# Softmax attention on one core: another order of scores, maxima matmuls and weighings on PE

**Trace summary.** One profiled execution on the slowest core, in us unless ns is written; L12 is line 12 of the kernel. 1 busy time (PEld: TensorE's weight loads), 2 busy tenths in 40 slices (PEclk: granted clock), 3 DMA queues, 4 the chain that ended last, 5 costly groups with the idle time before them and its releaser, 6 DMA issues. The chain is left out here.

```text
span 1866.7 us, 21571 instructions
## 1 busy us (share of the span) xinstructions
PE 1628.6 (87%) x7272; PEld 684.2 (37%) x7285; DVE 1353.9 (73%) x1951; ACT 837.3 (45%) x1493; POOL 222.5 (12%) x145
## 2 busy tenths in 40 slices
PE   6987589999999999999998888899994446589999
PEld 3433212222222222222221533366661112256665
DVE  5776788888888888888870686656657999745654
ACT  2433427767767667677677343322223000042222
POOL 2222300000000000000000022211101324301110
PEclk8998659999999999999999899899996777799999
DMA  6000410012001110011000000000000000000000
GB/s 169 3 0 1 123 29 8 15 27 40 8 10 31 27 21 6 27 27 23 2 1 2 1 0 0 0 1 1 0 1 0 0 1 0 1 1 6 6 6 6
DMA packets 32016, 29.42 MB, mean 16 GB/s; under 512 B 7788, under 2 KB 27032, under 8 KB 31928
## 3 DMA queue, kind: packets, MB, share of 16 engines
q1 hardware_dynamic: 31928, 28.31, 6.1%
HBM read 22.13 MB, written 4.19 MB: 14 GB/s over the span
## 5 line engine op out<-in xcount | busy, mean ns | idle before, releaser
L1382 DVE TENSOR_REDUCE mx<-ps 128x1 f32<-128x1024 f32 x512 | 604.5, 1220 | 134.2 <-PE ps L1269 130.8
L1269 PE MATMUL ps<-k,q 72*128 72x512 bf16 x1024 | 401.9, 407 | 26.7 <-PEq L967 14.9
L1304 PE MATMUL ps<-q,k 84*128 84x512 bf16 x1024 | 344.4, 382 | 14.6 <-ACT xn L1359 11.7
L1359 ACT ACTIVATE xT<-ps 128x512 f32<-128x512 f32 x512 | 265.2, 601 | 149.6 <-PE ps L1304 149.6
L1359 ACT ACTIVATE xn<-ps 128x512 f32<-128x512 f32 x512 | 266.2, 601 | 102.5 <-PE ps L1304 102.5
L1269 PEld LDWEIGHTS ps<-k,q 72*128 72x128 bf16 x1024 | 109.6, 115 | 333.0 <-DVE mx L1382 184.4
L854 ACT ACTIVATE silu<-ps 128x512 f32<-128x512 f32 x144 | 85.3, 596 | 265.2 <-PE ps L827 261.9
L1304 PEld LDWEIGHTS ps<-q,k 84*128 84x128 bf16 x1024 | 102.5, 102 | 171.1 <-ACT xn L1359 63.4
L889 DVE TENSOR_TENSOR hid<-ps,silu 128x512 f32<-128x512 f32 x144 | 97.8, 689 | 91.1 <-PE ps L831 89.4
L827 PE MATMUL ps<-xT,ew 128*128 (+1 forms) x288 | 151.0, 606 | 6.5 <-PEq L1750 4.8
L817 PEld LDWEIGHTS ps<-ew,hid 128*128 128x128 f32 x1152 | 138.7, 192 | 30.6 <-issue 29.9
(11 more groups left out here) (238 smaller groups left out, 1686.4 us busy)
## 6 DMA issues: line engine op xcount, KB each, us to landing
k<-k_parts SPq DMA_DIRECT2D x90, 64.0 KB
q<-q_parts SPq DMA_DIRECT2D x144, 32.0 KB
k<-k_parts SPq DMA_DIRECT2D x108, 32.0 KB
ew<-in_L_ffn_w_dram SPq DMA_DIRECT2D x2, 1024.0 KB
wraw<-in_L_ffn_w_dram SPq DMA_DIRECT2D x3, 512.0 KB, 6.8
q_parts<-part SPq DMA_DIRECT2D x4, 384.0 KB, 4.3
k_parts<-part SPq DMA_DIRECT2D x4, 384.0 KB, 2.6
v<-values SPq DMA_DIRECT2D x8, 144.0 KB, 5.0
```

The costliest lines, as they stand in the source:

```text
L1269: mm = nc.tensor.matmul(m.ps[:, S1B[i % 4], :], queries, k1[:, h, kc * CHUNK:(kc + 1) * CHUNK], start=True, stop=True)
L1304: nc.tensor.matmul(m.ps[:, S2_BANK[s], :], k2[:, h, kt * P:(kt + 1) * P], q[:, qc, h, :], start=True, stop=True).then_inc(s2_ready, 1)
L1359: nc.scalar.activation(ex[kt % P_RING][:, h, :], m.ps[:, S2_BANK[s], :], ACT.Exp).then_inc(exped, 1)
L1382: nc.vector.reduce_max(mx[:, h, qt, kc:kc + 1], m.ps[:, 2 * (i % 2):2 * (i % 2) + 2, :], AX.XY)\
```

**Old kernel.**

| what | value |
|---|---|
| median of 3 runs (lowest, highest) | 1872.74 us (1870.85, 1875.92) |
| the profiled execution's own time | 1868.55 us |
| its span | 1866.7 us |
| PE busy | 1628.6 us (87%) |
| DVE busy | 1353.9 us (73%) |
| ACT busy | 837.3 us (45%) |
| line 1382, DVE maxima, 512 | 604.5 us |
| line 1269, first-pass matmuls, 1024 | 401.9 us |
| line 1304, scores, 1024 | 344.4 us |
| line 1359, exponentials, 1024 | 531.4 us in two rows (265.2 and 266.2) |
| line 1283, weighings, 2048 matmuls | 268.6 us in two rows (134.7 and 133.9) |
| 500 to 600 us: PE, DVE, ACT busy | 97.97, 82.64, 70.94 us |
| granted PE clock, 300 to 1000 us | 1.00 |

**Reference program.**

```python
qkv = jnp.einsum('bsd,ed->bse', x, qkv_w) + qkv_b
qkv = qkv.reshape(b, s, 3, H, HD)                    # s = 2048, H = 16, HD = 8
q, k, v = (jnp.transpose(qkv[:, :, i], (0, 2, 1, 3)) for i in range(3))
scores = jnp.einsum('bhqe,bhke->bhqk', q, k) * scale
attn = jax.nn.softmax(scores, axis=-1)
out = jnp.einsum('bhqk,bhke->bhqe', attn, v)
```

**Change tried.** PE's order within a turn becomes: one score, a pair of first-pass matmuls, three scores, another pair, the weighing of this same turn. Scores run three steps ahead of the turn across unit borders, and the banks of the scores rotate by the step's number over the whole stage, so that the irregular last step goes. First-pass matmuls go in pairs in 32 slots per unit; `LEAD` and `HOLE` are counted in slots (8 and 1), where they were counted in steps (12 and 3). ACT copies a unit's output after the third exponential of the next unit rather than the fourth. The numbers of instructions stay.

```diff
@@ -33,8 +33,8 @@
 ROWS = PARTS * PARTS * HD
 ROWS_M = ROWS + PARTS * GH
 VC = HD + 1
-LEAD = 12
-HOLE = 3
+LEAD = 8
+HOLE = 1
 PART_RING = 4
 P_RING = 2
 
@@ -1117,12 +1117,9 @@
         neg_turned = m.sb("neg_turned", [P, 32, TPC], BF16, stack=stack)
         S1B, S2B, AVB = [0, 1, 2, 3], [4, 5, 6], 7
 
-        S2_BANK = [S2B[s % 3] for s in range(STEPS - 1)] + [S2B[1]]
-        S2_SINCE = [next(d for d in range(1, STEPS) if S2_BANK[s - d] == S2_BANK[s]) for s in range(STEPS)]
-
-
-        done = [max(0, (k + 1 - HOLE) * STEPS // (STEPS - HOLE)) for k in range(-1, STEPS)]
-        S1_IN = [range(done[k], done[k + 1]) for k in range(STEPS)]
+        SLOTS = 2 * TILES
+        done = [max(0, (k + 1 - HOLE) * PAIRS // (SLOTS - HOLE)) for k in range(-1, SLOTS)]
+        S1_IN = [range(done[k], done[k + 1]) for k in range(SLOTS)]
         block = stack.enter_context(nc.Block())
 
 
@@ -1250,33 +1247,50 @@
 
         @block.tensor
         def _(pe):
-            def first_pass(g, qc, i):
-
-                h, qt, kc = i // (TPC * CHUNKS), i // CHUNKS % TPC, i % CHUNKS
-
-                if i == 0 and qc > 0:
-                    pe.wait_ge(q_loaded[qc], DMAS_Q * (g + 1))
-                elif i == 0 and not (isinstance(g, int) and g == 0):
-                    pe.wait_ge(q_loaded[qc], DMAS_Q * g)
-                if qc == 0 and i % (TPC * CHUNKS) == 0 and not (isinstance(g, int) and g == 0):
+            def first_pass(u, i):
+
+                g, qc = u // CHUNKS, u % CHUNKS
+                h, qt = 2 * i // (TPC * CHUNKS), 2 * i // CHUNKS % TPC
+                if i == 0 and u > 0:
+                    pe.wait_ge(q_loaded[qc], DMAS_Q * (g + 1 if qc > 0 else g))
+                if qc == 0 and g > 0 and 2 * i % (TPC * CHUNKS) == 0:
                     pe.wait_ge(k1_loaded[h], DMAS_K * g)
-
-                if i % 2 == 0 and not (isinstance(g, int) and g == 0 and qc == 0 and i < len(S1B)):
-                    pe.wait_ge(s1_used, (g * CHUNKS + qc) * PAIRS + (i // 2 - 1))
-
-
+                if u > 0 or i >= 2:
+                    pe.wait_ge(s1_used, u * PAIRS + i - 1)
                 queries = q[0:ROWS, qc, h, :].rearrange("r (p t) -> r t p", t=TPC)[:, qt, :]
-                mm = nc.tensor.matmul(m.ps[:, S1B[i % 4], :], queries,
-                                      k1[:, h, kc * CHUNK:(kc + 1) * CHUNK], start=True, stop=True)
-                if i % 2 == 1:
-                    mm.then_inc(s1_ready, 1)
-
-            def weigh(g, qc, kt, first=False):
-
-                u = g * CHUNKS + qc
+                for kc in (2 * i % CHUNKS, 2 * i % CHUNKS + 1):
+                    mm = nc.tensor.matmul(m.ps[:, S1B[2 * (i % 2) + kc % 2], :], queries,
+                                          k1[:, h, kc * CHUNK:(kc + 1) * CHUNK], start=True, stop=True)
+                mm.then_inc(s1_ready, 1)
+
+            def ahead(u, slot):
+
+                v = u + 1 + (slot + LEAD) // SLOTS
+                if v < UNITS:
+                    for i in S1_IN[(slot + LEAD) % SLOTS]:
+                        first_pass(v, i)
+
+            def score(n):
+
+                if n >= UNITS * STEPS:
+                    return
+                u, s = n // STEPS, n % STEPS
+                g, qc, kt, h = u // CHUNKS, u % CHUNKS, s // GH, s % GH
+                if s == 0:
+                    pe.wait_ge(max_loaded, DMAS_M * (u + 1))
+                if qc == 0 and h == 0 and kt % (TILES // 2) == 0:
+                    pe.wait_ge(k2_loaded[kt // (TILES // 2)], DMAS_K * (g + 1))
+                if n >= len(S2B):
+                    pe.wait_ge(exped, n - len(S2B) + 1)
+                nc.tensor.matmul(m.ps[:, S2B[n % len(S2B)], :], k2[:, h, kt * P:(kt + 1) * P], q[:, qc, h, :],
+                                 start=True, stop=True).then_inc(s2_ready, 1)
+
+            def weigh(u, kt):
+
+                g, qc = u // CHUNKS, u % CHUNKS
                 if qc == 0 and kt % (TILES // 2) == 0:
                     pe.wait_ge(v_loaded[kt // (TILES // 2)], 16 * (g + 1))
-                if kt == 0 and not first:
+                if kt == 0 and u > 0:
                     pe.wait_ge(out_stored, u)
                 pe.wait_ge(exped, u * STEPS + (kt + 1) * GH)
                 for h in range(GH):
@@ -1285,60 +1299,23 @@
                                             skip_group_check=True)
                 last.then_inc(av_done, 1)
 
-            def unit(g, qc, last, first=False):
-
-                u = g * CHUNKS + qc
-                after = [(g, qc + 1), (g, qc + 2)]
-                after = [(a, b) if b < CHUNKS else (a + 1, b - CHUNKS) for a, b in after]
-
-                def ahead(s):
-                    if last and (qc == CHUNKS - 1 or (qc == CHUNKS - 2 and s + LEAD >= STEPS)):
-                        return
-                    for i in S1_IN[(s + LEAD) % STEPS]:
-                        first_pass(*after[(s + LEAD) // STEPS], i)
-
-                def score(s):
-                    kt, h = s // GH, s % GH
-                    if not (first and s < len(S2B)):
-                        pe.wait_ge(exped, u * STEPS + (s - S2_SINCE[s] + 1))
-                    nc.tensor.matmul(m.ps[:, S2_BANK[s], :], k2[:, h, kt * P:(kt + 1) * P], q[:, qc, h, :],
-                                     start=True, stop=True).then_inc(s2_ready, 1)
-
-                pe.wait_ge(max_loaded, DMAS_M * (u + 1))
+            nc.tensor.matmul(m.ps[:, AVB, :], zeros[:, 0:P], zeros[:, :], start=True, stop=True)
+            for i in range(PAIRS):
+                first_pass(0, i)
+            for i in range(S1_IN[LEAD].start):
+                first_pass(1, i)
+            for n in range(len(S2B)):
+                score(n)
+            for u in range(UNITS):
                 for kt in range(TILES):
-                    if qc == 0 and kt % (TILES // 2) == 0:
-                        pe.wait_ge(k2_loaded[kt // (TILES // 2)], DMAS_K * (g + 1))
-                    s = kt * GH
-                    score(s)
-                    score(s + 1)
-                    ahead(s)
-                    score(s + 2)
-                    ahead(s + 1)
-                    score(s + 3)
-                    ahead(s + 2)
-                    if kt >= 1:
-                        weigh(g, qc, kt - 1, first)
-                    elif qc >= 1:
-                        weigh(g, qc - 1, TILES - 1)
-                    elif not first:
-                        weigh(g - 1, CHUNKS - 1, TILES - 1)
-                    ahead(s + 3)
-
-
-            nc.tensor.matmul(m.ps[:, AVB, :], zeros[:, 0:P], zeros[:, :], start=True, stop=True)
-            for i in range(STEPS):
-                first_pass(0, 0, i)
-            for i in range(S1_IN[LEAD].start):
-                first_pass(0, 1, i)
-            unit(0, 0, False, True)
-            for qc in range(1, CHUNKS):
-                unit(0, qc, False)
-            for g in range(1, GROUPS - 1):
-                for qc in range(CHUNKS):
-                    unit(g, qc, False)
-            for qc in range(CHUNKS):
-                unit(GROUPS - 1, qc, True)
-            weigh(GROUPS - 1, CHUNKS - 1, TILES - 1)
+                    n = u * STEPS + kt * GH
+                    score(n + 3)
+                    ahead(u, 2 * kt)
+                    score(n + 4)
+                    score(n + 5)
+                    score(n + 6)
+                    ahead(u, 2 * kt + 1)
+                    weigh(u, kt)
 
         @block.scalar
         def _(act):
@@ -1348,29 +1325,20 @@
                 nc.scalar.activation(outs[:, bass.ts(u, 1), :].rearrange("p u t -> p (u t)"), m.ps[:, AVB, :],
                                      ACT.Copy).then_inc(out_stored, 1)
 
-            def unit(g, qc, last, first=False):
-                u = g * CHUNKS + qc
-                for kt in range(TILES):
-                    for h in range(GH):
-                        s = kt * GH + h
-                        act.wait_ge(s2_ready, u * STEPS + (s + 1))
-                        if h == 0 and not (first and kt < P_RING):
-                            act.wait_ge(av_done, u * TILES + (kt - P_RING + 1))
-                        nc.scalar.activation(ex[kt % P_RING][:, h, :], m.ps[:, S2_BANK[s], :], ACT.Exp).then_inc(exped, 1)
-                    if kt == 0 and not first:
-                        store_out(u - 1)
-
             low = 64
             nc.scalar.activation(k2[low:ROWS_M, :, :], own_row[low:ROWS_M, :].unsqueeze(2).to_broadcast([ROWS_M - low, GH, T]),
                                  ACT.Copy).then_inc(ones_stored, 1)
-            unit(0, 0, False, True)
-            for qc in range(1, CHUNKS):
-                unit(0, qc, False)
-            for g in range(1, GROUPS - 1):
-                for qc in range(CHUNKS):
-                    unit(g, qc, False)
-            for qc in range(CHUNKS):
-                unit(GROUPS - 1, qc, True)
+            for u in range(UNITS):
+                for kt in range(TILES):
+                    for h in range(GH):
```

(8 more changed lines are left out.)

**After the run.** The edit saved 1.5% of the run time.

The kernel after takes 1844.78 us (median of 4 runs, 1840.17 to 1850.54), beside 1871.99 us for the kernel before (median of 4): ratio 0.9852, 95% interval 0.9821 to 0.9884, that is 27.2 us less. The predicted time was 1857 us and the range 1837 to 1872 us. The profiled execution took 1840.17 us, with a span of 1838.4 us.

What follows compares the result with a forecast made beforehand. It took PE's work, 2.84 us a turn, to bound the loop; 45.4 us plus 1.2 us of waits made a unit of 46.6, 18 us saved over 15 units, less 2 us for the prelude: 1857 us, range 1837 to 1872.

Steps and rivals of the forecast that it cites:

- PE sets the pace, a good turn is its floor of 2.84 us, and waits make up the rest of 2.99 us: In the loop, PE has no idle row in good turns of 2.84 us; a unit averages 2.99 us because other turns wait.
- the sum: Per unit with maxima: 45.4 us at PE's floor plus 1.2 us of remaining waits, giving 46.6 us.
- The share of 1.05 us for the weighing: Within PE's good turn of 2.84 us: 1.05 us for a weighing, the rest eight bf16 matmuls of 0.22 us each.
- The long turns wait for DVE's maxima: In the loop before the change, turns beyond 2.84 us wait on PE for DVE's maxima, as before the matmul at 566.96.
- pairs spaced over the turn needn't wait for DVE: In steady turns, DVE needs 2.36 us for two maxima, so pairs spaced over the turn shouldn't wait.
- One cause for the 2.4 us a unit that were to be had: Per unit of 16 turns, at most 47.83 - 16 x 2.84 = 2.4 us could be gained, all from waits for DVE's maxima.
- The ring of score, exponential, pair and weighing closes in 2.82 us, just under the floor: ACT's ring in the new order: 2.38 us without maxima, plus 0.44 for a pair, giving 2.82, under PE's 2.84.
- The feared way to 1901 us: In the loop, pairs and exponentials fall into step, every turn waits at 3.1 us, about 1901 us; slower had chance 0.12.
- Two stalls of 0.4 us and 0.4 us for the copy, 1.2 us a unit: At a unit's end, two PE stalls of 0.4 us; the output copy before the fourth exponential about 0.4 us; total 1.2.
- A longer prelude gives back 2 us: Before the loop, seven pairs for unit 1 rather than about five cost some 2 us of the saving.

**Why the forecast of the time held, and what it had mis-sized.**

The main cause of the gain is that a pair of first-pass matmuls no longer straddles the weighing. (A unit has 16 turns; a turn has four scores, four first-pass matmuls and one weighing, save for a few.) A pair fills the two PSUM banks that one DVE maximum reads. Where its two matmuls stood on either side of the weighing, the banks were held through 0.34 + 0.98 + 0.44 + 1.28 = 3.04 us (first matmul to weighing, weighing, second matmul to maximum, maximum to the next use of the banks), while PE's own work in a turn takes 2.81 to 2.84. With only the first-pass matmuls put elsewhere, in undivided pairs and in the slots of the change, the kernel before took 1855.4 us, 16.4 of the 27.0 us gained against 1871.8; in the changed kernel, with one matmul per turn put behind the weighing again, 1899.8 us (one run) rather than 1844.8. The second cause is the fixed rotation of the score banks: alone it gave 1863.5 us, 8.2 us less, since a unit's last score no longer waits 0.48 us for an exponential only two steps back. Both together gave 1848.0 us with the old order of scores and weighings; so the new order brought at most what is left to 1844.8 us, which is less than the spread of the runs.

Point by point:

- **PE sets the pace, a good turn is its floor of 2.84 us, and waits make up the rest of 2.99 us.** Right in kind. The floor was a little lower: undivided pairs run in 2.815 us (half of two turns, 5.63). Over 16 turns that is 0.4 us a unit that the sum didn't have. The share of 1.05 us for the weighing was its busy time; the next matmul starts 0.98 us after it, which moves time within the 2.84 us and not the 2.84 us.
- **The long turns wait for DVE's maxima.** Right, but the forecast didn't ask why DVE, with 2.36 us of work in a turn, came late in some turns and not in others. It wasn't slow: it had the pair late, because the pair's second matmul came a weighing after the first. Two kernels that differ in one step of lead, and so in where the pairs fall, took 1859.3 and 1913.3 us (some 7 of these 54 us are a fallen clock). That pairs spaced over the turn needn't wait for DVE, as the forecast said, held in the steady turns.
- **One cause for the 2.4 us a unit that were to be had.** Wrong. Of the seven long turns of a unit before, one (3.32 us) was the irregular last step of the banks, and six were the straddling pairs, two of them (3.26 and 3.48 us) with a step that holds two matmuls besides. The diff said that the irregular step goes; it wasn't looked for in the turns. The sum was safe from this because it ran from the floor up and not from the waits down. For this part, 8 us by itself, the forecast gave no reason of its own, and in so far it came out by luck.
- **The ring of score, exponential, pair and weighing closes in 2.82 us, just under the floor.** Borne out: where an empty slot left PE with less to do, the ring by itself took 2.81 us from exponential to exponential; steady turns are 2.81 and 2.82 us, with no idle row on PE, and 2.38 us without maxima, in the last unit, as before. In the old order undivided pairs give the same 2.81 us, so the new order neither gained nor lost here. The feared way to 1901 us, every turn waiting as the bad ones did, did not come; dividing a pair is what brings it (1899.8 us).
- **Two stalls of 0.4 us and 0.4 us for the copy, 1.2 us a unit.** The two stalls came as estimated: PE waited 0.40 us for DVE between the two pairs of the one slot and 0.43 us for an exponential in the next turn, and the turn of 3.68 us is 0.87 over the steady one (the first stall and the extra pair; the second stall stands in the place of the pair that the next turn lacks). The copy and the floor are the terms that were mis-sized: the turn at the copy takes 3.01 us, 0.19 over the steady one rather than 0.4, and the same where the copy stays after the fourth exponential. Together 1.06 us. Unit: 16 x 2.815 + 1.06 = 46.10, where the forecast had 46.6. The difference of 0.5 us in 15 units is 7.5 us, most of the 12 us between 1857 and 1844.8; the start of the loop gives 1 us more (next point), and the rest isn't traced to a cause and is less than the spread of the kernel's own runs, 1840.2 to 1850.5.
- **A longer prelude gives back 2 us.** Right in itself: from the end of the first unit's short chain to the first score, 259.25 to 264.00 us before and 258.14 to 265.01 after, 2.1 us more. But this chain came 1.1 us earlier, so the first score is only 1.0 us later rather than 2.

The Trainium skill's page "Perfetto Trace Analysis", section "Identifying Performance Opportunities", says that consistent bubbles on the engine that should be saturated can mean too little SBUF or PSUM for the next tile. The trace agrees as to the place, a wait for banks in five of the six turns of the stretch (0.32 us of a weight load's idle time ended by DVE in four of them, 0.73 in the last), but not as to the amount: the same four banks were enough in the order that fills a pair without a pause.

**What to carry to other kernels.**

Where two producers' results are consumed together, issue them back to back: a long instruction between them holds their buffers for its whole length, and neither engine's busy time shows it. When turns of a loop have two lengths, write down the starts of one instruction per turn over a whole period and explain each long turn by itself: here two causes of different size stood in one average of 2.99 us. And a rotation that breaks at a border costs a full wait there, 0.48 us a unit in this kernel, which a running index avoids.

**What the runs showed of the hardware that was not expected.**

In the kernel before's order with LEAD 12 and no empty steps, the clock of TensorE fell in the middle of the loop. The windows of that kernel (stretch, length, busy us of PE, PEld, DVE, ACT, POOL with instructions, then granted clock, DMA share, GB/s):

```profile
605.00:612.00 7.00, 6.98 (x38) 2.10 (x36) 5.58 (x5) 4.78 (x10) 0.00 (x0) 1.00 0.01 2
...
618.50:624.00 5.50, 5.50 (x21) 1.26 (x18) 2.45 (x2) 2.28 (x4) 0.00 (x0) 0.50 0.25 78
...
626.00:632.00 6.00, 5.97 (x33) 1.76 (x32) 4.63 (x5) 4.58 (x10) 0.00 (x0) 1.00 0.00 1
```

For at least 5.5 us the granted clock is 0.50, that is 1.2 rather than 2.4 GHz, and the turn there takes 5.02 us rather than 3.04. Before it the clock had been 1.00 through turns with about 0.2 us of waiting each (3.04 us against 2.84), and then PE idled 0.97 us, until 615.54, for a maximum. The unit took 52.87 us, 2.7 more than this kernel's regular 50.15; three others of the thirteen units between copies took 51.3 to 51.6, and their windows show granted clocks of 0.76 to 0.81. In the other units the same wait was followed by no fall. Why it fell in some units and not in others stays open. The other kernels keep 1.00 from 300 to 950 us. The Trainium skill's page "TensorE: Matmul & The Clock Gate", section "HAM oscillation — how this bites in real kernels", describes such a fall after waits for DMA; here it followed waits for DVE, of under 1 us each.
